# Adding the shared weights to the experts' weights seven steps earlier in a token tower

### What is the reference?

```python
h = relu(flat @ Wi.T + bi)
for l in range(n_layers):                       # 2 layers, 128 x 128 weights
    shared = (einsum('nd,shd->snh', h, Ws[l]) + bs[l][:, None, :]).mean(axis=0)   # one shared expert
    routed = zeros_like(h)
    for e in range(n_experts):                  # 16 experts, one for every 256 tokens
        ye = h @ Wr[l, e].T + br[l, e]
        routed = routed + where((route == e)[:, None], ye, 0.0)
    h = relu(shared + routed + h)
out = h @ Wo.T + bo
```

### What was edited?

Nine parts of `mlp_weights` run on VectorE at the head of steps 13 to 16 of iteration 0, in groups of 3, 2, 2 and 2, where they ran at the head of steps 0 to 6 of iteration 1, in groups of 2, 1, 1, 1, 1, 1 and 2. Part 0 adds the identity to the shared weights (two small instructions), each of the parts 1 to 8 adds the shared weights to two experts. The instructions themselves, their operands and their number stay.

```diff
             def step(b, par, s):
                 v = nc.vector
                 attends, before, prepares, looks = on(b)
-                if is_it(b, 1) and s < 7:
-                    for part in ((0, 1), (2,), (3,), (4,), (5,), (6,), (7, 8))[s]:
+                if is_it(b, 0) and 13 <= s < 17:
+                    for part in ((0, 1, 2), (3, 4), (5, 6), (7, 8))[s - 13]:
                         mlp_weights(part)
```

### What did one profiled run look like?

One profiled execution on the slowest core, in us unless ns is written; L12 is line 12 of the kernel. 1 busy time (PEld: TensorE's weight loads), 2 busy tenths in 40 slices (PEclk: granted clock), 3 DMA queues, 4 the chain that ended last, 5 costly groups with the idle time before them and its releaser, 6 DMA issues.

```text
span 648.4 us, 9306 instructions
## 1 busy us (share of the span) xinstructions
PE 595.5 (92%) x2926; PEld 376.3 (58%) x2926; DVE 360.8 (56%) x898; ACT 333.1 (51%) x537; POOL 318.3 (49%) x369
## 2 busy tenths in 40 slices
PE   0568889989999999999999999999999999999998
PEld 0344544555766566655666566655666566655566
DVE  4468746974456635674456635664367625477222
ACT  5123344345654565455655565455664465445555
POOL 5657573686436843576526843576524520143011
PEclk9999999989999999999999999999999999999999
DMA  6355754015521355106521345106530235100211
GB/s 86 65 110 135 157 99 105 6 24 127 140 59 17 78 135 122 21 11 139 138 61 16 76 105 144 30 10 141 128 73 9 63 84 139 42 17 18 81 34 49
DMA packets 52721, 50.16 MB, mean 77 GB/s; under 512 B 26114, under 2 KB 37186, under 8 KB 52674
## 3 DMA queue, kind: packets, MB, share of 16 engines
q1 hardware_dynamic: 48098, 44.59, 26.5%
q0 software_dynamic: 4096, 4.20, 7.6%
q10 hardware_dynamic: 480, 0.79, 0.5%
HBM read 7.47 MB, written 4.19 MB: 18 GB/s over the span
## 4 chain that ended last, share of the span: by engine, by line
PE 80%; DVE 7%; DMA 4%; issue 3%; DVEq 2%; ACT 2%; SPq 1%; POOL 1%; ACTq 0%
PE Y L740 19%; PE S L721 10%; PE S L722 9%; PE F L837 8%; PE M L795 7%; PE S L795 5%; PE T L766 4%; PE F L842 4%; PE F L815 4%; PE F L823 2%; PE T L771 2%; DMA Q<-QKl 2%; DVEq L956 1%; DMA G<-in_table,rows_all 1%; DVE pm L1039 1%
## 5 line engine op out<-in xcount | busy, mean ns | idle before, releaser
L634 ACT ACTIVATE prob<-S 128x1024 f32<-128x1024 f32 (+2 forms) x160 | 143.3, 896 | 155.8 <-PE S L722 153.2
L740 PE MATMUL Y<-prob,X 128*64 128x512 f32 (+3 forms) x640 | 158.7, 554 | 0.0
L493 POOL DMA_INDIRECT G<-in_table,rows_all x128 | 127.2, 993 | 33.0 <-issue 24.9
L721 PE MATMUL S<-Q,K 128*128 128x512 f32 (+1 forms) x320 | 129.2, 408 | 11.1 <-DVE pm L1036 4.5
L722 PE MATMUL S<-Q,K 128*128 128x512 f32 (+1 forms) x320 | 116.4, 368 | 0.0
L1039 DVE TENSOR_REDUCE pm<-M 128x1 f32<-128x512 f32 x93 | 64.1, 690 | 57.3 <-PE M L795 57.0
L1039 DVE TENSOR_REDUCE pm<-S 128x1 f32<-128x512 f32 x99 | 67.4, 688 | 46.2 <-PE S L795 46.0
L721 PEld LDWEIGHTS S<-Q,K 128*128 128x128 f32 x320 | 60.6, 190 | 36.4 <-issue 20.3
L795 PEld LDWEIGHTS M<-K,Q 128*128 128x128 f32 x146 | 27.5, 188 | 84.6 <-issue 37.9
L795 PE MATMUL M<-K,Q 128*128 128x512 f32 (+2 forms) x146 | 68.4, 469 | 1.1 <-DVE pm L1039 1.1
L621 ACT ACTIVATE hid<-F,wexp 128x256 f32<-128x256 f32 x112 | 47.0, 470 | 39.7 <-PE F L837 39.5
(11 more groups left out here) (139 smaller groups left out, 812.3 us busy)
## 6 DMA issues: line engine op xcount, KB each, us to landing
K<-QKh SPq DMA_DIRECT2D x61, 128.0 KB, 2.4
Q<-QKh SPq DMA_DIRECT2D x61, 128.0 KB, 2.4
wexp<-experts SPq DMA_DIRECT2D x60, 129.0 KB, 2.0
K<-QKl SPq DMA_DIRECT2D x32, 128.0 KB, 2.4
Q<-QKl SPq DMA_DIRECT2D x32, 128.0 KB, 2.4
H<-G SPq DMA_DIRECT2D x8, 512.0 KB, 3.3
out<-O SPq DMA_DIRECT2D x32, 128.0 KB, 1.9
G<-in_table,rows_all POOLq DMA_INDIRECT x128, 3.7
```

What stands on the lines that cost most here:

```text
L493: nc.gpsimd.indirect_dma_start(out=G[nb % 2][:, t, :], out_offset=None, in_=table_rows, in_offset=bass.IndirectOffsetOnAxis(ap=rows_all[:, ...
L634: nc.scalar.activation(prob[s % PBUF][:, first:end], S[s % 2][:, first:end], ACT.Exp).then_inc(p_ready, 1)
L721: nc.tensor.matmul(dst, K1[par][:, ks], Q1[par][:, qs], start=True, stop=False)
L740: ins = nc.tensor.matmul(Y[D * half:D * half + D, q0:q0 + w], X[par][:, part[0], :], prob[s % PBUF][:, col:col + w], start=first and not ( ...
```

### What were the times without the change?

| what | value |
|---|---|
| median of 3 runs (lowest to highest) | 649.95 us (648.85 to 651.0) |
| time of the profiled execution; its span | 650.13 us; 648.4 us |
| TensorE matmul (PE) busy | 595.5 us, 92% |
| VectorE (DVE) busy | 360.8 us, 56% |
| ScalarE (ACT) busy | 333.1 us, 51% |
| GpSimd (POOL) busy | 318.3 us, 49% |
| share of the chain that ended last: PE, DVE | 80%, 7% |

### What did the forecast say?

The prediction took TensorE to bound the kernel and summed 649.95 - 3.5 (waits and half clock removed) + 0.7 (step 15) + 0.7 (longer sums) = 647.9 us, range 646.2 to 650.0 us.

### Did it help?

New time over old: 0.9970, so close to no change.

| | before | after |
|---|---|---|
| median of 8 runs (lowest to highest) | 649.61 us (648.16 to 651.0) | 647.5 us (646.73 to 648.55) |
| ratio, 95% interval | | 0.9970 (0.9957 to 0.9982) |
| profiled execution; its span | 650.13 us; 648.4 us | 647.29 us; 645.5 us |
| TensorE busy, VectorE busy | 595.5 us, 360.8 us | 594.8 us, 359.7 us |

The kernel is 2.1 us faster by the medians (649.61 - 647.5). The busy times have hardly changed: what went is waiting.

A forecast was written before the change was run, and what follows sets the result against it.

The forecast's parts named there:

- TensorE bounds the kernel: Whole kernel: TensorE bounds it, losing time at the change only when VectorE's reductions are late; gains there should reach the end.
- The pair's wait: Second iteration, behind the last pair of weight sums: about 1.4 us of TensorE's 1.6 us wait goes without the pair.
- The other wait: Steps 0 to 6 of the second iteration: TensorE's 0.5 us wait for VectorE, counted as 0.4 us of gain.
- The half clock: Behind the long wait in the second iteration: 3.4 us at half speed, expected to go with the wait, gaining 1.7 us.
- The loss in step 15 of the first iteration: A pair of sums ahead of two reductions there delays the scores that wait for them: 0.7 us lost.
- the forecast's own two times: Step 15, first iteration: VectorE's reductions end at about 103.1 us; the scores waiting for them stood at 102.51 us.
- The sums running longer beside GpSimd: Steps 13 to 16 of the first iteration: the moved sums run longer beside GpSimd's work, 0.7 us lost.
- The strongest way to the other side: VectorE enters step 17 late, TensorE's gaps grow some 2 us, the clock falls there (1.7 us): about 651.5 us.

### Why was the prediction right in its total, and wrong in several terms?

The main cause of the measured outcome: in step 6 of the second iteration (each iteration has 20 steps) two sums of experts' weights stood on VectorE ahead of the reduction that frees a bank for TensorE's next scores. TensorE waited 1.59 us there; with the sums moved it waits 0.16 us. With that pair alone moved, and the other six sums left where they were, the kernel took 647.61 us against 649.34 us, and with all moved but that pair it took 649.05 us, the same as before within the measurement (ratio 0.9995, interval 0.9981 to 1.0008). The whole change took it from 649.61 to 647.5 us.

Point by point, with the forecast's steps first:

- TensorE bounds the kernel, and a VectorE that is late with a reduction reaches the end. Right. TensorE's part from step 6 of the second iteration to the last norm sum is 437.9 us in the changed kernel, in that with only the pair moved and in both with sums kept in step 6, so what is won or lost by step 6 is carried to the end.
- The pair's wait, forecast 1.4 us: measured 1.42 us (3.42 us from the norm sum in step 5 to the scores of step 6, now 2.00 us).
- The other wait, forecast 0.4 us: mis-sized. From step 17 of the first iteration to step 5 of the second the profiles took 26.98 us before and 26.05 us in the changed kernel, 0.93 us won. The row of waits showed only the 0.46 us of one matmul. Most of the rest is in the scores of step 5, which stood behind a sum that took 1.80 us in place of 0.69 us beside a GpSimd subtraction: they started 0.60 us behind the start of the matmul before them, and 0.33 us in the changed kernel (the lines are below). The medians are too coarse to show this gain: the kernel with only the last pair moved, which has neither this gain nor the 0.40 us loss told below, is 0.1 us behind the changed one.
- The half clock, forecast 1.7 us of gain: mis-sized, the largest of the errors. I took the clock of one profiled execution for that of every one. With a wait of 1.6 us there, 4 of 36 further executions had a mean clock of 0.997 or less. In the profiled execution of before it cost 1.5 us, in the median next to nothing. That a fall goes with the stall is borne out: with four sums in step 6 the wait was 2.81 us, the mean clock was 0.997 or less in 5 of 6 executions (0 of 9 of the kernel before beside them), and the kernel took 650.95 us.
- The loss in step 15 of the first iteration, forecast 0.7 us: the scores there waited 0.40 us. The direction and the place were right. The pair held the reductions up by 1.21 us (102.26 - 101.05) where I had put 1.4 us, and the forecast's own two times, 103.1 and 102.51 us, are 0.6 us apart and not 0.7 us.
- The sums running longer beside GpSimd, forecast 0.7 us: wrong for this place. None ran longer there; all eight took 685 to 697 ns.

What is left is 0.93 + 1.42 - 0.40 = 1.95 us, against 2.1 us between the medians. The forecast, 1.4 + 0.4 + 1.7 - 0.7 - 0.7 = 2.1 us of gain, came out at 647.9 us and the measurement at 647.5 us, but that is luck, as the errors cancelled: a clock term of 1.7 us that is rarely there stood against two losses that were put at 1.4 us and are 0.4 us, and the gain in the earlier steps was put at half of what it is.

The strongest way to the other side that was named, VectorE late into step 17 of the first iteration and a fall of the clock there, did not come: the clock was 1.00 from 92 to 140 us. (Its sum took 0.6 us for the longer sums, where the forecast took 0.7 us.) VectorE idles 0.23 us in step 16 for TensorE's matmul and so has caught up, and the wait in step 18 (0.97 us) is as long as without any sums.

VectorE's timeline of the kernel before, and GpSimd's, show the slow sum of step 4:

```profile
128.18 1.80 DVE L947 TENSOR_TENSOR experts<-experts 128x516 f32<-128x516 f32 x1
```

```profile
127.15 2.28 POOL L507 TENSOR_TENSOR xn<-H,stat 128x1024 f32<-128x1024 f32 x1 [3.70 <-DVE stat L958]
```

TensorE's scores of step 5 and the matmul ahead of them, in the kernel before:

```profile
129.79 0.50 PE L795 MATMUL M<-K,Q 128*128 128x512 f32 x1
130.39 0.35 PE L721 MATMUL S<-Q,K 128*128 128x256 f32 x1
```

and in the changed kernel:

```profile
130.14 0.50 PE L795 MATMUL M<-K,Q 128*128 128x512 f32 x1
130.47 0.28 PE L721 MATMUL S<-Q,K 128*128 128x256 f32 x1
```

The sum began 1.03 us into GpSimd's subtraction, and ended 0.55 us after it (128.18 + 1.80 = 129.98, and 127.15 + 2.28 = 129.43). That fits a sum that stood still until GpSimd was done. The Trainium skill, "SBUF — State Buffer", in "SBUF: two separate sides", says of a VectorE operation with two SBUF inputs and a GpSimd operation that reads SBUF that whichever starts first gets the shared ports for the whole instruction, and the other fully blocks; the trace agrees, with those ends. In the new place GpSimd mostly gathers, and all eight sums ran at their own length:

```profile
L947 DVE TENSOR_TENSOR experts<-experts x8: 685/690/697, 93.0 to 105.0; 128x516 f32<-128x516 f32 x8
```

On the clock: TensorE ran at 1.00 until a stretch in which it was busy for 2.41 of 4 us, and behind that at 0.50, 1.2 GHz. With all sums moved but the last pair 2.42 of 4 us were followed by 1.00, and so were 1.89 of 4 us in one execution with four sums in step 6. The Trainium skill, "TensorE: Matmul & The Clock Gate", in "Part 1: The HAM clock gate", says that the gate is set by how busy the engine has been recently, and that the moment at which the clock rises under steady work varies from run to run. On the first the runs agree: a longer wait made a low clock frequent (a mean of 0.997 or less in 0 of 20, 4 of 36 and 5 of 6 executions with waits of up to 0.43, 1.6 and 2.8 us). For the fall they show the like of the second: a given wait did not decide it.

With no sums at all the kernel is 1.5 us faster than the changed one by the medians (646.02 us, four executions), and the 0.40 us wait explains a part. In the profiles, the stretch behind step 6 is 437.29 us there and 437.90 us in the changed kernel. Two waits of TensorE, near 273 and 430 us, account for it: they are 0.34 and 0.37 us shorter without sums. TensorE's lines of the changed kernel, and VectorE's ahead of them:

```profile
273.20 0.50 PE L795 MATMUL M<-K,Q 128*128 128x512 f32 x1 [0.60 <-DVE pm L1039]
430.66 0.47 PE L721 MATMUL S<-Q,K 128*128 128x512 f32 x1 [0.55 <-DVE pm L1036]
```

```profile
272.12 0.43 DVE L1112 TENSOR_TENSOR H<-att,H 128x256 f32<-128x256 f32 x1 [0.44 <-issue]
429.92 0.21 DVE L960 TENSOR_SCALAR stat<-stat 128x16 f32<-128x16 f32 x1 [0.43 <-issue]
```

and TensorE's of the kernel without sums:

```profile
272.69 0.49 PE L795 MATMUL M<-K,Q 128*128 128x512 f32 x1 [0.26 <-DVE pm L1039]
429.82 0.47 PE L721 MATMUL S<-Q,K 128*128 128x512 f32 x1 [0.18 <-DVE pm L1036]
```

Ahead of each long wait VectorE idles for 0.44 and 0.43 us and waits for nothing that the profile shows. Both pauses stand ahead of the same instructions in all five kernels that have the sums, wherever these stand, and are absent without them. So this 0.6 us goes with the sums' instructions being in the kernel at all, and not with their place. What the pauses are, no run here shows.

What stays open besides: what the medians have beyond these two parts, with four executions only, and what brought about the 0.54 us wait for a DMA in the one profile of the changed kernel. The sums stood in step 13 of three other kernels without it.

### What carries over to other kernels?

Work that has a free choice of place belongs where the engine that does it idles and nobody waits for what stands behind it: in the profiles the same eight sums cost TensorE 2.35 us (0.93 + 1.42) where VectorE was busy for 86% of the time (23.07 of 26.98 us), and 0.40 us where it was busy for half of it (7.61 of 14.81 us). To size it, look for the wait that ends behind the piece, and check the order on the engine at the new place step by step: the end of the reductions against the start of the consumer.

A lower clock in one profile is one draw. Before it is priced into a change, read the mean clock of the other executions; only a stall that is long enough to bring the fall in most of them is worth its price.

### What did the runs show of the hardware?

The step from rare to usual is steep: with 1.6 us of waiting the mean clock was 0.997 or less in 4 of 36 executions, with 2.8 us at the same place in 5 of 6. With the longer wait the kernel was 2.3 us slower than before by the medians (650.95 and 648.60 us). Its longer waits, less what it gained in other steps, explain 0.25 us (45.46 us from step 13 of the first iteration to the scores of step 6 of the second, against 45.21 us). If the rest is the clock, that is an estimate of 2.1 us. The one execution with four sums that kept 1.00 took 649.64 us, 1.3 us under the median of these runs, and it was 0.7 us later than the kernel before already at the start of step 13 (93.23 and 92.49 us). With that the two figures agree within 0.1 us.

VectorE pauses of 0.39 to 0.49 us that wait for nothing in the profile stand at fixed instructions of a kernel. Without the ten instructions of the sums all but the first of them moved or went, and with that two waits of TensorE shrank from 0.60 to 0.26 us and from 0.55 to 0.18 us.
